# Value products of a block's first step issued one step later in layer-1 attention

### What does this kernel compute?

```python
q = heads(x @ Wq + bq)          # H = 16 heads, dk = 64, L = 2048
k = heads(x @ Wk + bk)
v = heads(x @ Wv + bv)
scores = jnp.einsum('bhid,bhjd->bhij', q, k) / jnp.sqrt(jnp.float32(dk))
bias = rel_emb[:, rel_idx]      # rel_idx = i - j + L - 1
attn = jax.nn.softmax(scores + bias[None], axis=-1)
out = jnp.einsum('bhij,bhjd->bhid', attn, v)
```

### What does the change do?

The value products of steps 16, 32, 48 and so on up to 496, each the first of a block, are no longer issued in iteration s = step + 2 of the loop, but in the next iteration, after its score products and ahead of the value products that belong there. The very first block is not touched. All waits inside `av` and `qk` stay as they are.

```diff
             if s + 1 < 512:
                 qk(s + 1)
-            if s >= 2:
+            first = s >= 16 and (s - 2) % 16 == 0 and s < 512
+            if s >= 16 and (s - 2) % 16 == 1 and s < 513:
+                av(s - 3)
+            if s >= 2 and not first:
                 av(s - 2)
             if s < 512 and hp + 1 < NP:
```

### What does the profiler show before the change?

The page is one execution under the profiler, slowest core; times in us unless marked ns, Lnnn a source line. Parts: engine busy times, 40 slices in busy tenths (PEclk is TensorE's granted clock), DMA queues, the critical chain, the costliest instruction groups (busy, mean ns, idle before and its releaser), DMA issues.

```text
span 2252.4 us, 31802 instructions; the slowest of 8 cores (2241.8 to 2252.4 us)
## 1 busy us (share of the span) xinstructions
PE 2044.2 (91%) x10762; PEld 888.7 (39%) x10762; DVE 1125.3 (50%) x1949; ACT 818.5 (36%) x990; POOL 186.9 (8%) x230
## 2 busy tenths in 40 slices
PE   0579958988989999999998999999999999999999
PEld 0234425544422332233222344444444444444444
DVE  3555156655358877777777323223334334334333
ACT  1115424443158888888888310110110110110110
POOL 1000033432000000000000100000000000000000
PEclk9999979999999999999999999999999999999999
DMA  8202511242171021101103642242242242242203
GB/s 177 72 24 38 89 49 67 76 104 57 47 204 47 1 47 46 25 22 47 37 1 38 95 56 29 29 57 28 38 75 38 38 75 38 38 75 38 38 10 150
DMA packets 99354, 127.31 MB, mean 57 GB/s; under 512 B 22144, under 2 KB 71680, under 8 KB 99072
## 3 DMA queue, kind: packets, MB, share of 16 engines
q0 software_dynamic: 79888, 54.80, 18.4%
q1 hardware_dynamic: 19312, 70.48, 9.2%
HBM read 163.08 MB, written 16.98 MB: 80 GB/s over the span
## 4 chain that ended last, share of the span: by engine, by line
PE 72%; ACT 9%; DVE 8%; issue 5%; DMA 4%; POOL 1%; SPq 1%; DVEq 0%; ACTq 0%; POOLq 0%
PE ps L810 30%; PE ps L825 15%; ACT arena L983 9%; PE ps L747 6%; PE ps L497 4%; PE ps L736 3%; PE ps L722 3%; DMA arena<-x 3%; PE ps L474 3%; PE ps L648 2%; PE ps L610 2%; DVE arena L1277 2%; PE ps L598 1%; DMA arena<-x_d 1%; DVE arena L1306 1%
## 5 line engine op out<-in xcount | busy, mean ns | idle before, releaser
L810 PE MATMUL ps<-arena 128*128 128x512 bf16 x3072 | 665.6, 380 | 0.0
L983 ACT ACTIVATE arena<-ps 128x1024 bf16<-128x1024 f32 x512 | 511.0, 1025 | 100.1 <-PE ps L736 84.1
L810 PEld LDWEIGHTS ps<-arena 128*128 128x128 bf16 x3072 | 300.9, 98 | 363.5 <-issue 2.2
L893 ACT ACTIVATE arena<-ps 128x512 bf16<-128x512 f32 x192 | 114.6, 597 | 820.6 <-PE ps L810 820.6
L1306 DVE TENSOR_TENSOR arena<-arena 128x1024 bf16<-128x1024 bf16 x512 | 346.1, 688 | 130.7 <-ACT arena L983 128.6
L747 PE MATMUL ps<-arena 128*65 128x512 bf16 x1024 | 319.8, 394 | 43.2 <-DVE arena L1277 33.9
L825 PE MATMUL ps<-arena 128*128 128x512 bf16 x1536 | 332.5, 379 | 0.0
L1337 DVE TENSOR_TENSOR arena<-arena,ps 128x512 bf16<-128x512 bf16 x128 | 88.1, 688 | 288.3 <-PE ps L810 288.3
L1350 DVE TENSOR_TENSOR arena<-arena,ps 128x512 f32<-128x512 f32 x192 | 132.1, 688 | 196.9 <-PE ps L825 196.9
L825 PEld LDWEIGHTS ps<-arena 128*128 128x128 bf16 x1536 | 150.3, 98 | 181.2
L736 PE MATMUL ps<-arena 64*128 64x512 bf16 x1024 | 201.5, 390 | 10.9 <-DVE arena L1269 9.0
(11 more groups left out here) (143 smaller groups left out, 1457.3 us busy)
## 6 DMA issues: line engine op xcount, KB each, us to landing
arena<-x SPq DMA_DIRECT2D x32, 512.0 KB, 4.1
arena<-erel_d SPq DMA_DIRECT2D x16, 992.0 KB, 9.5
x_d<-arena SPq DMA_DIRECT2D x16, 512.0 KB, 2.8
arena<-x_d SPq DMA_DIRECT2D x16, 512.0 KB, 15.7
arena<-cmb_d SPq DMA_DIRECT2D x16, 512.0 KB, 8.8
arena<-gate_w POOLq DMA_DIRECT2D x16, 512.0 KB, 11.1
arena<-up_w POOLq DMA_DIRECT2D x16, 512.0 KB, 12.8
arena<-down_w POOLq DMA_DIRECT2D x16, 512.0 KB, 14.4
```

Source lines behind the costliest of these rows:

```text
L810: m = e.matmul(bank(2 * (i % 3) + which), w[:, ci, (k % 2) * 128:(k % 2 + 1) * 128], xnT[:, ci, tb * 512:(tb + 1) * 512], start=(ci == 0), ...
L893: e.activation(sg[i % 4], bank(2 * (i % 3)), AF.Silu).then_inc(a_si, 1)
L983: e.activation(attn[s % 4], ps[:, (s % 2) * 1024:(s % 2) * 1024 + 1024], AF.Exp).then_inc(a_ex, 1)
```

### What were the times without the change?

| | us |
|---|---|
| median of 3 runs | 2258.53 (2253.74 to 2263.1) |
| profiled execution's own time | 2253.94 |
| its span on the slowest core | 2252.4 |
| spans of the 8 cores | 2241.8 to 2252.4 |
| PE busy | 2044.2 (91%) |
| ACT busy | 818.5 (36%) |
| DVE busy | 1125.3 (50%) |
| between 740 and 1240 us (attention): PE busy | 459.93 of 500 |
| the same, ACT busy | 422.75 |
| the same, DVE busy | 384.33 |

### What did the forecast say?

TensorE was taken to set the pace in layer-1 attention, ScalarE in the last head pair. 27 x 0.63 = 17 us plus 4 x 0.4 = 1.6 us, about 18.5 us less, gave 2240 us, range 2234 to 2249.

### Did it help?

New time over old: 0.9922, so faster.

The changed kernel takes 0.9922 of the time before, with a 95% interval of 0.9897 to 0.9947: medians of 12 executions each, run side by side, are 2244.62 us for it and 2263.45 us for the kernel before; the few executions in which a whole die ran at a far lower clock are not in the ratio. A second comparison, at another time, gave 0.9922 again, 0.9906 to 0.9939, with 2232.93 us against 2250.63 us. That is 17.6 us less (0.0078 x 2250.63). The granted clock in the attention is 1.00 before and after (740 to 1240 and 740 to 1230 us), so it has no part in this.

What follows compares the result with a forecast made beforehand.

Steps and rivals of the forecast that it cites:

- The total: Whole program: 17 us from boundaries with projection products plus 1.6 us from those without, about 18.5 us less, giving 2240 us.
- The size per boundary: Layer-1 attention block boundaries: 0.31 us plus an estimated 0.32 us out from behind the hole, 0.63 us each, 27 times, 17 us.
- Do the score products fit into the hole?: At the boundary shown: the exp they need is over by about 971.95, well before 973.19, so they fit.
- it would wait for the first value product instead of for scores: ScalarE at the boundary shown: idled 1.46 us for scores; would wait for the first value product, done near 973.8.
- The last head pair: Four boundaries without projection products: ScalarE paces and idles 0.54 us at each; gain 4 x 0.4 = 1.6 us.
- The way to the other side: At boundaries: exp-held score products delay the value product past the copy; 0.39 us x 31 = 12 us, 2271 us; slower 0.02.

### Why was the prediction right, and where it erred?

**The main cause.** The kernel became faster because TensorE, which issues in order and sets the pace in the blocks with projection products, stands idle for less time while VectorE copies out the previous block's sum. Of the hole before the first value product, 0.65 us per block is now filled with a projection product and score products that never needed the copy. The idle time that ended with the copy fell from 33.9 to 12.9 us, the ordinary block from 18.71 to 18.06 us. With the projection product alone moved ahead a block gained 0.21 us, with the score products alone 0.44 us, together 0.65 us; the same postponement in the middle of a block, where TensorE isn't idle, gained nothing (0.9993 of the time, 0.9968 to 1.0019). In the four blocks of the last head pair, which have no projection products, ScalarE sets the pace; there the gain is 0.38 us a block, all of it from the earlier score products.

**The total.** I forecast a gain of about 18.5 us and 2240 us (2234 to 2249). The ratio of 0.9922, found twice, is 17.6 us; blocks add up to 19.1 us. The medians of the changed kernel were 2244.62 us and 2232.93 us in the two comparisons, whose kernels before stood at 2263.45 and 2250.63 us: the absolute figure depends on the comparison by more than half the gain.

**The size per boundary.** I took 0.63 us, made of 0.31 us for the projection product and 0.32 us for the score products. The sum holds (0.65), the parts don't: 0.21 and 0.44. The distance from the projection product's start to the start of the score products, 0.31 us, was read as the projection product's cost, but about 0.10 us of it comes with the score products, whatever they follow: in the trace of before, two value products take 0.46 us from their start to the next one's where a projection product follows (966.54 to 967.00) and 0.55 us where score products follow (968.50 to 969.05). Such a start-to-start distance prices an instruction only together with its successor.

**Do the score products fit into the hole?** I argued that the exp they wait for would be over well before the copy. So it was: in the changed kernel, with a projection product between them, they started 0.64 us after the preceding ones, without any wait (956.82 to 957.46). With the score products alone moved ahead, and no projection product in between, they waited 0.24 us for it, still inside the hole.

**ScalarE.** I said that it would wait for the first value product instead of for scores, and less. It idles 0.86 us instead of 1.46 at the boundary that I read, and 0.51 us instead of 1.11 at an ordinary one.

**The last head pair: the step that failed.** I took "ScalarE idles 0.54 us at a boundary" from an exp at 1243.69 us, and set 0.4 us per block from it. That was not a boundary. Just before it a value product had waited 0.77 us for VectorE's bias multiply (L1306), which stood behind the normalisation of the block before in VectorE's queue; this hole lies in the middle of the block, and is still 0.57 us in the changed kernel. At the true boundaries of that pair ScalarE idled 1.31 us, now 0.93 us, and a block gained 0.38 us. In the kernel before:

```profile
1219.67 6.64 ACT L983 ACTIVATE arena<-ps 128x1024 bf16<-128x1024 f32 x7 [1.31 <-PE ps L736]
...
1242.62 0.59 PE L747 MATMUL ps<-arena 128*65 128x512 bf16 x2 [0.77 <-DVE arena L1306]
```

and in the changed kernel, a boundary and then the place in the middle:

```profile
1211.72 6.60 ACT L986 ACTIVATE arena<-ps 128x1024 bf16<-128x1024 f32 x7 [0.93 <-PE ps L747]
...
1218.90 4.69 ACT L986 ACTIVATE arena<-ps 128x1024 bf16<-128x1024 f32 x5 [0.57 <-PE ps L736]
```

The estimate of 1.6 us came out near the measured 1.5 us by luck, not by its reason.

**The way to the other side.** I named 2271 us for the case that the value product, now behind score products that wait for an exp, starts after the copy is done. It didn't happen with one step, but putting the value products off by two steps made just this wait: 0.36 us before the score products, then 1.18 us of ScalarE idle, and the block 0.26 us longer than with one step, 0.9942 of the time before instead of 0.9922. There the first value product started 0.79 us after the copy was done, with one step 0.15 us (at an ordinary boundary). So the wait is real and sets in between one step and two, but it only took back a part of the gain: the kernel with two steps is still 13 us faster than before, and my 2271 us would have been slower.

**The banks.** The Trainium skill (Perfetto Trace Analysis, Matmuls) advises that independent groups of matmuls rotate through different PSUM banks, so that the evacuation of one overlaps the next one's matmuls. The trace agrees on what happens without it: the sum stays in banks 4 and 5, and the copy of 1.22 us left 1.00 us of idle TensorE at an ordinary boundary, 0.36 us after the change. No run here rotates these banks.

### What carries over to other kernels?

When an in-order engine waits for a buffer that another one is emptying, look at the instructions queued behind the waiting one: what doesn't need the buffer can be issued first, and is worth just its own time, up to the length of the hole, and only if that engine sets the pace. Stop before the moved work itself has to wait, and before what was put off becomes another engine's wait; here one step gave 0.65 us per ordinary block and two steps 0.39. Measure such a change by the period between two repeated instructions, which held to 0.02 us here, where whole times moved by 12 us between comparisons.

### What did the runs show of the hardware?

In the first comparison, the granted clock of cores 0 and 1 fell in short pieces during the mixture of experts, while TensorE was busy without a break. Here are 6 us and 10 us of that stage on core 1, with the columns PE, PEld, DVE, ACT and POOL busy, granted clock, DMA share and GB/s:

```profile
1236.00:1242.00 6.00, 6.00 (x24) 2.50 (x23) 0.69 (x1) 1.19 (x2) 0.00 (x0) 0.81 1.03 183
1250.00:1260.00 10.00, 10.00 (x48) 4.58 (x47) 1.89 (x3) 1.79 (x3) 2.50 (x3) 1.00 0.03 2
```

and the same on core 3:

```profile
1236.00:1242.00 6.00, 6.00 (x30) 2.70 (x29) 0.86 (x2) 1.19 (x2) 0.00 (x0) 1.00 0.00 0
1250.00:1260.00 10.00, 10.00 (x48) 4.54 (x47) 2.06 (x3) 1.79 (x3) 0.00 (x0) 1.00 0.80 123
```

A full clock is 2.4 GHz; 0.81 is neither that nor half of it. In 6 us core 1 began 24 matmuls where core 3 began 30, and over the stage this cost core 1 the 15.6 us (1020.7 - 1005.1). The Trainium skill (TensorE: Matmul & The Clock Gate, Seeing it yourself) describes a limit on peak current that takes a whole die to 13/16 of the clock, 81.2%. The level agrees with the 0.81 here. That the whole die is taken agrees only in part: in the profiled execution cores 2 and 3 of the same die kept 0.985 and 0.988, while in one execution of the kernel before, beside other kernels, all four cores of die 0 had a mean of 0.815. Why it came often in one comparison and seldom in the others stays open.

A second thing was the tie between value products and exps. In this kernel an exp can't begin before the value product four steps back has read its buffer, so a delayed value product can cost ScalarE time: in the last head pair, where ScalarE paces, value products put off in mid-block stood behind score products that waited 0.45 us for an exp, the next exp was held for 0.27 us, and the block took 0.38 us more.
